# One wait on GpSimd taken out, ahead of the first weight split of the last expert stage

### What does this kernel compute?

```python
x = _layernorm(x + _L1_xattn_ref(x, ctx_512, ...), axis=-1)      # "norm5" in the kernel
x = _layernorm(x + _L1_ffn_ref(x, ...), axis=-1)                 # "norm6"

def _L1_ffn_ref(x, w_router, we1, we3, we2, ws1, ws3, ws2):      # E = 16, H = 128, D = 256
    probs = jax.nn.softmax(xt @ w_router, axis=-1)
    top_w, top_i = jax.lax.top_k(probs, 4)
    ...                                                           # cw: normalized gates, T x E
    g = jax.nn.silu(jnp.einsum('td,edh->teh', xt, we1)) * jnp.einsum('td,edh->teh', xt, we3)
    moe_out = jnp.einsum('teh,ehd->td', g * cw[:, :, None], we2)
    shared = jax.nn.silu(xt @ ws1) * (xt @ ws3) @ ws2
    out = shared / 5 + moe_out * 4 / 5
```

### What was edited?

It deletes the wait for all 8 tiles of norm5 that stands on GpSimd ahead of the first split. The split reads the loaded weights `raw` and writes `w_hi` and `w_lo`; it reads nothing of x.

```diff
@@ -1724,7 +1724,6 @@
                     if more:
                         split_down(i, 1)
 
-                pool.wait_ge(s_norm5, NT)
                 split_up(0, 0)
                 with pool.Fori(0, PIECES // 2 - 1) as i:
                     own.enter(i, 4)
```

### What does the profiler show before the change?

How to read it: one execution, slowest core, us unless ns; L and a number is a source line. 1 busy time by engine, 2 the same in 40 slices (tenths; PEclk the granted TensorE clock), 3 DMA queues, 4 the chain that set the end, 5 groups by cost and what they waited for, 6 DMA issues and landing times. The chain is left out here.

```text
span 891.4 us, 14554 instructions
## 1 busy us (share of the span) xinstructions
PE 798.9 (90%) x4727; PEld 683.5 (77%) x4733; DVE 571.6 (64%) x1659; ACT 424.4 (48%) x1193; POOL 499.5 (56%) x409
## 2 busy tenths in 40 slices
PE   6889999999999876792889999999988599999995
PEld 5678888888888765491677888888876388888885
DVE  4796966868769466225667677766736654555555
ACT  5264635636446544170365764666653533233232
POOL 4857277657587351514355564556431367777764
PEclk9999999999999997797899999999999799999998
DMA  6220711212416112553001111011001011111111
GB/s 202 72 95 1 237 49 46 95 42 101 134 33 189 48 54 67 188 116 94 31 19 36 54 54 54 1 54 54 24 1 38 13 36 53 40 48 53 35 41 48
DMA packets 58331, 59.09 MB, mean 66 GB/s; under 512 B 5392, under 2 KB 49312, under 8 KB 58272
## 3 DMA queue, kind: packets, MB, share of 16 engines
q1 hardware_dynamic: 57504, 56.24, 20.6%
q0 software_dynamic: 768, 2.10, 0.7%
HBM read 50.00 MB, written 8.32 MB: 65 GB/s over the span
## 5 line engine op out<-in xcount | busy, mean ns | idle before, releaser
L897 ACT ACTIVATE a_probs<-bank,a_neg_peak 128x128 f32<-128x128 f32 (+1 forms) x256 | 103.2, 428 | 89.3 <-DVE a_neg_peak L1005 89.3
L925 ACT ACTIVATE a_probs<-a_probs,a_row_inv 128x128 f32<-128x128 f32 (+1 forms) x256 | 92.0, 447 | 19.2 <-DVE a_row_inv L1013 19.2
L1005 DVE CUSTOM_DVE_ANT_0 bank<-bank,causal 128x128 f32<-128x128 f32 (+1 forms) x256 | 82.4, 394 | 16.6 <-PE bank L767 16.1
L903 ACT ACTIVATE a_probs_t<-bank 128x512 f32<-128x512 f32 x96 | 53.9, 596 | 76.5 <-PE bank L787 76.5
L126 PE MATMUL bank<-a_wo_hi,a_ot_hi 128*128 128x256 f32 x256 | 75.3, 294 | 7.5 <-DVE a_ot_lo L1025 7.5
L406 POOL TENSOR_TENSOR a_wk_hi<-raw_k,one 128x512 fp32r<-128x512 f32 (+1 forms) x24 | 21.6, 902 | 102.2 <-DMA raw_k<-in_L_attn_w_k_dram 47.6
L1713 POOL TENSOR_TENSOR d_h_lo<-d_h,d_h_hi 128x512 fp32r<-128x512 f32 x40 | 51.7, 1293 | 45.5 <-ACT d_h_hi L1833 31.9
L806 PE MATMUL bank<-a_probs_t,a_vals 128*128 128x256 f32 x256 | 76.5, 380 | 0.0
L128 PE MATMUL bank<-a_wo_hi,a_ot_lo 128*128 128x256 f32 x256 | 73.7, 288 | 0.0
L127 PE MATMUL bank<-a_wo_lo,a_ot_hi 128*128 128x256 f32 x256 | 73.6, 288 | 0.0
L1919 DVE TENSOR_TENSOR d_h<-d_silu,bank 128x512 f32<-128x512 f32 x40 | 27.5, 688 | 71.9 <-PE bank L128 70.5
(11 more groups left out here) (314 smaller groups left out, 2415.1 us busy)
## 6 DMA issues: line engine op xcount, KB each, us to landing
d_raw<-in_L_ffn_we_dram SPq DMA_DIRECT2D x48, 128.0 KB, 2.2
raw_k<-in_L_attn_w_k_dram SPq DMA_DIRECT2D x8, 512.0 KB, 6.7
raw_q<-in_L_attn_w_q_dram SPq DMA_DIRECT2D x8, 512.0 KB, 5.8
raw_v<-in_L_attn_w_v_dram SPq DMA_DIRECT2D x8, 512.0 KB, 7.4
raw_o<-in_L_attn_w_o_dram SPq DMA_DIRECT2D x8, 512.0 KB, 3.6
kv<-_L_ffn_expert_masks_dram SPq DMA_DIRECT2D x16, 256.0 KB, 3.0
kvt<-_L_ffn_expert_masks_dram SPq DMA_DIRECT2D x16, 256.0 KB, 3.2
raw_q<-in_L_attn_Wq_dram SPq DMA_DIRECT2D x8, 512.0 KB, 4.7
```

The lines of the kernel that those rows point to most:

```text
L897: nc.scalar.activation(probs[s % 2][:, i, at:at + width], c.banks[i][:, at:at + width], ACT.Exp, bias=neg_peak[:, n:n + 1], scale=-1.0, ac ...
L903: nc.scalar.activation(probs_t[:, i * BANK:(i + 1) * BANK], c.banks[3 + (3 * s + i) % 2][:], ACT.Copy).then_inc(s_pt_free, 1)
L925: last = nc.scalar.activation(part, part, ACT.Copy, scale=row_inv[:, s % 2, n + r:n + r + 1])
L1005: last = nc.vector.tensor_tensor_reduce(part, part, mask, -1.0, 3e38, ALU.add, ALU.min, neg_peak[:, n + r:n + r + 1])
```

### How long did it take before?

| | before |
|---|---|
| median of 3 runs | 893.23 us (892.32 to 894.67) |
| profiled execution, its own time | 893.23 us, span 891.4 us |
| PE busy | 798.9 us (90%) |
| DVE busy | 571.6 us (64%) |
| POOL (GpSimd) busy | 499.5 us (56%) |
| ACT busy | 424.4 us (48%) |
| L1695 and L1697 on POOL (the splits of this stage) | 33.1 us and 40.8 us, 40 instructions each |
| idle of POOL ahead of L1695, in all | 1.5 us, released by DVE x L1194 |

### Did it help?

The kernel now needs 0.61% more time.

The kernel became slower: 899.38 us median (893.0 to 903.4, 14 runs) against 894.06 us (889.29 to 897.08, 14 runs), a ratio of 1.0061 with a 95% interval of 1.0041 to 1.0082. That is 5.3 us, where no change was forecast. The profiled execution took 897.82 us, span 896.0 us.

The account below looks back on a forecast made before the run. It took a serial chain (norm5 roots, VectorE's norm, transposes, router matmuls, first expert matmul) to bound the kernel there, without GpSimd after the roots. The 1.49 us was not passed on, sum 0 us: 893.2 us, range 891.9 to 894.6.

Parts of the forecast that it names:

- Nobody was waiting for the split: First split, GpSimd: starts at about 704.75 instead of 706.24; TensorE came 3.3 us after its end, so gain 0 us.
- the idle time of GpSimd ahead of the low part of the activations: GpSimd before 718.42: the 1.49 us is not passed on; idle grows from 7.43 to about 8.9 us.
- The overlap: First split beside VectorE's four norm instructions, 1.39 us on the chain: price at most some tenths of a microsecond.
- The way to the other side: Norm instructions on the chain held by SBUF lockout for three split instructions, 3.4 us, giving 896.6 us; slower: chance 0.03.

### Why was the prediction wrong?

**The main cause.** The deleted wait was keeping GpSimd off VectorE's norm instructions, which lie on the chain that sets the end. With the wait gone, four split instructions of GpSimd (1.04 to 1.26 us each) run beside the four norm instructions of the second half, and those took 4.85 us instead of 1.38. Each norm instruction ended 0.14 or 0.15 us behind the end of one split instruction. The measured loss is 5.3 us, from 894.06 to 899.38 us.

In the profiled executions the stretch from there to the first `down` matmul grew from 18.65 to 24.67 us, by 6.02 us. Of that, 3.47 us is the hold, and 2.55 us goes with TensorE's clock at half of full speed (1.2 GHz instead of 2.4). About half of it, 1.25 us, stands right behind the idle time of 4.30 us in which the clock fell. The other 1.31 us comes from a second fall in 716 to 720 us, with TensorE busy, whose cause is open.

What shows it: with the norm written so that its second tensor comes from PSUM, beside the same early splits, its four instructions took 1.66 us and the kernel 894.74 us (ratio 1.001, 0.9989 to 1.0031). With that one tensor read from SBUF they took 5.24 us and the kernel 899.59 us. With the wait moved behind the first split, so that two split instructions overlap instead of four, the norm took 3.11 us and the kernel 896.77 us. With the hold left alone and 18 idle matmuls (nothing reads their result) filling TensorE's gap, the clock stayed at full level, the stretch was 22.11 us (3.46 more than before the change) and the kernel 896.91 us.

The Trainium skill, "SBUF — State Buffer", section "SBUF: two separate sides", says that VectorE shares one pair of SBUF ports with GpSimd, as an exclusive lock held for a whole instruction, and that VectorE needs it in a 2-port perf mode, or with two SBUF inputs against a GpSimd instruction that reads SBUF, as the splits do. The traces agree on all three forms: held with one tensor scaled from SBUF to SBUF (4.85 us), held with two SBUF tensors (5.24 us), free with one in SBUF and one in PSUM (1.66 us). No run here shows the ports or the perf mode themselves.

Point by point:

- **Nobody was waiting for the split, so starting it 1.49 us earlier brings nothing, and from GpSimd's next work on everything stands as before.** The first half is right: with the norm's second tensor in PSUM the splits were as early and nothing was held, and the kernel took 894.74 us, within noise of the kernel before. The second half is wrong: the idle time of GpSimd ahead of the low part of the activations was forecast to grow from 7.43 to about 8.9 us and grew to 13.64, as the chain behind it had become later.
- **The overlap costs "at most some tenths of a microsecond", since a split of 1.30 us runs beside VectorE's additions into x at 0.40 us each.** Wrong, and this is the step that failed: 3.47 us. The instruction that waited was off the chain, but what it was kept away from was on it. And the price was read from the wrong form. Those additions read one tensor from PSUM and one from SBUF, and that form was not held anywhere: all 160 of them took between 0.473 and 0.484 us; the norm reads and writes SBUF only. The split's own length says nothing, as it is VectorE that waits: in the changed kernel the four splits took 4.77 us from start to end, against 4.75 us before.
- **The way to the other side: the two engines shut each other out for the length of three split instructions, 3.4 us, which gives 896.6 us.** The mechanism was the right one, and slower was given a chance of 0.03. That its size is so near the measured 3.47 us is partly luck: it added three split instructions to the norm, while four were in the way and the norm instructions fitted in behind their ends. It left out the clock, 2.55 us more in the profiled execution, and the measured time lay beyond 896.6 us.

The trace of the kernel before did hold the sign. One COPY from SBUF to SBUF on VectorE, eight times in the program, is 0.28 us long by its median (0.283 us at least), but once 4.39 us and once 0.92. The view of its source line, and the timelines of DVE and POOL around the long one, in the kernel before:

```profile
L1043 DVE COPY a_work<-sim x8: 283/284/4393, 34.2 to 267.9; 128x256 f32<-128x256 f32 x8
```

```profile
34.17 4.39 DVE L1043 COPY a_work<-sim 128x256 f32<-128x256 f32 x1
```

```profile
33.83 4.59 POOL L694 TENSOR_TENSOR x<-x,rows 128x2048 f32<-128x2048 f32 x1
```

It began while a GpSimd instruction ran, and ended at 38.56, 0.14 us after that one's end at 38.42. The copy of 0.92 us ended at 126.20, 0.15 us after the end of a GpSimd instruction at 126.05. A mean of 877 ns beside a median of 284 was the row to open.

### What carries over to other kernels?

Before a wait on GpSimd is removed as useless, ask what its instructions will then run beside: in these traces each VectorE instruction that read only SBUF was held until a wide GpSimd instruction beside it ended, so four short ones paid four times. Take the price of an overlap from a row of the same form, with operands in the same memories, and look for instructions whose longest time is many times their median. And when a hold leaves TensorE idle, add what the clock takes right afterwards: here 1.25 us on top of 3.47, and possibly the 1.31 us of the second fall.

### What did the runs show of the hardware that was not expected?

- The hold goes one for one beside the splits of 128x512. Norm instructions of 0.41 us took at most 1.42 us, and the last of the four ended 0.15 us after the last of four split instructions. GpSimd hardly paid: four splits took 4.77 us from start to end beside the single-tensor form, and 705.04 + 1.32 - 701.35 = 5.01 us beside the form with two SBUF tensors, against 4.75 us in the kernel before. Beside a GpSimd instruction on 4 columns, which began while the norm ran, the norm's other half took its usual 1.38 us.
- The granted clock fell a second time in the changed kernel, to 0.56 in 716 to 718 us and 0.59 in the next 2 us, with PE busy for all of the time since 710. This made the stretch 1.31 us longer. In the run with the PSUM operand it fell to 0.50 in one window though TensorE had been waiting only 0.43 and 0.99 us ahead of its transposes, and then was busy without a break from 710 us on. Its PE by windows (window, length, PE busy and instructions, granted clock, DMA share, GB/s):

```profile
710.00:712.00 2.00, 2.00 (x18) 1.00 0.00 0
712.00:714.00 2.00, 2.00 (x9) 0.85 0.03 8
714.00:716.00 2.00, 2.00 (x7) 0.50 0.00 0
```

That run's stretch is 724.98 - 704.51 = 20.47 us, 1.82 us more than before. Its norm, with the copy, accounts for 1.90 - 1.38 = 0.52 us of it, and the rest goes with this dip. The run with the wait behind the first split has it too (0.64 in 716 to 718 us and 0.51 in the next 2 us, 1.32 us longer). In the kernel before, in the run with both tensors in SBUF and in the run with the filled gap, no such dip follows. Each kernel was profiled in one execution, so how often it comes is not known. Why it comes with TensorE busy was not tried and stays open.
